# First stage of a two-layer model: rotation on VectorE alone with three groups in flight, norm applied by ScalarE, three PSUM pairs

## The edit

The loops of the stage are written out group by group. ScalarE applies the norm (an activation with a scale and a shift for each tile); GpSimd prepares scale and shift with three operations on 128x4 and no longer rotates. VectorE computes both halves of the rotation of group t-1, adds the biases of group t and takes the statistics of group t+2, interleaved. There are three PSUM pairs where there were two, xn_t has two buffers, and TensorE turns group t+1 between the second and third projection of group t. The load of the first group is issued before the bias and the rotation tables. The core of the diff:

```diff
+    PAIRS = 3
+    BN = 2 * GT + 1
...
-        rstd = ph.sb("rstd", [P, GT])
+        minus = ph.sb("minus", [P, 2, GT])
+        rstd = ph.sb("rstd", [P, 2, GT])
+        shift = ph.sb("shift", [P, 2, GT])
-        xn_t = ph.sb("xn_t", [P, KD, GP])
+        xn_t = ph.sb("xn_t", [P, 2, KD, GP])
-        ps_q = [ph.ps(f"ps_q{i}", [P, 1024]) for i in range(2)]
+        ps_q = [ph.ps(f"ps_q{i}", [P, 1024]) for i in range(PAIRS)]
...
+            def load(t):
+                if t >= 2:
+                    sp.wait_ge(applied, GT * (t - 1))
+                sp.dma_start(x_in[:, t % 2, :, :], x[t * GP:(t + 1) * GP, :].rearrange("(n q) c -> q n c", q=P)).then_inc(x_landed[t % 2], 16)
+
+            load(0)
...
         def _(v):
+            def measure(t):
+                v.wait_ge(x_landed[t % 2], 16 * (t // 2 + 1))
                 for i in range(GT):
+                    v.bn_stats(stats[:, t % 2, i, :], x_in[:, t % 2, i, :]).then_inc(norm, 1)
+            def gather_stats(t):
+                v.wait_ge(norm, BN * t + GT)
+                if t >= 2:
+                    v.wait_ge(roots, 3 * (t - 1))
+                for i in range(GT):
+                    v.bn_aggr(mv[:, t % 2, i, :], stats[:, t % 2, i, :]).then_inc(norm, 1)
+            def add_eps(t):
+                v.wait_ge(norm, BN * t + 2 * GT)
+                v.tensor_scalar(veps[:, t % 2, :], mv[:, t % 2, :, 1], EPS, None, ALU.add).then_inc(norm, 1)
+            def add_bias(t, i):
+                v.wait_ge(projected, t * GT + i + 1)
+                if t >= 2 and i == 0:
+                    v.wait_ge(first_half, 3 * (t - 1))
+                    v.wait_ge(second_half, 3 * (t - 1))
+                ps = ps_q[(t * GT + i) % PAIRS]
+                v.tensor_tensor(qk_raw[:, t % 2, i, :, :, :].rearrange("q h d e -> q (h d e)"),
+                                ps[:, 0:2 * D], bias[:, 0:2 * D], ALU.add).then_inc(biased, 1)
+                v.tensor_tensor(flat(v_sb[:, t * GT + i:t * GT + i + 1, :]), ps[:, 2 * D:C3],
+                                bias[:, 2 * D:C3], ALU.add).then_inc(biased, 1)
+            def cosines(t):
+                v.wait_ge(biased, 2 * GT * (t + 1))
+                if t:
+                    v.wait_ge(first_half, 3 * t)
+                v.tensor_tensor(prod[:, 0, :, :, :], qk_raw[:, t % 2, :, :, :, 0], rotary(t, 0), ALU.mult).then_inc(first_half, 1)
+            def sines(t):
+                v.tensor_tensor(prod[:, 1, :, :, :], qk_raw[:, t % 2, :, :, :, 1], rotary(t, 1), ALU.mult).then_inc(first_half, 1)
+            def subtract(t):
+                v.wait_ge(first_half, 3 * t + 2)
+                v.tensor_tensor(rotated(t, 0), prod[:, 0, :, :, :], prod[:, 1, :, :, :], ALU.subtract).then_inc(first_half, 1)
+            def second_sines(t):
+                if t:
+                    v.wait_ge(second_half, 3 * t)
+                v.tensor_tensor(prod[:, 2, :, :, :], qk_raw[:, t % 2, :, :, :, 0], rotary(t, 1), ALU.mult).then_inc(second_half, 1)
+            def second_cosines(t):
+                v.tensor_tensor(prod[:, 3, :, :, :], qk_raw[:, t % 2, :, :, :, 1], rotary(t, 0), ALU.mult).then_inc(second_half, 1)
+            def add(t):
+                v.wait_ge(second_half, 3 * t + 2)
+                v.tensor_tensor(rotated(t, 1), prod[:, 2, :, :, :], prod[:, 3, :, :, :], ALU.add).then_inc(second_half, 1)
+            for t in range(2):
+                measure(t)
+                gather_stats(t)
+                add_eps(t)
+            v.wait_ge(consts_in, 32)
+            for t in range(N + 1):
+                if t < N:
+                    add_bias(t, 0)
+                if t:
+                    cosines(t - 1)
+                if t + 2 < N:
+                    measure(t + 2)
+                if t:
+                    sines(t - 1)
+                if t < N:
+                    add_bias(t, 1)
+                if t + 2 < N:
+                    gather_stats(t + 2)
+                if t:
+                    subtract(t - 1)
+                    second_sines(t - 1)
+                if t < N:
+                    add_bias(t, 2)
+                if t + 2 < N:
+                    add_eps(t + 2)
+                if t:
+                    second_cosines(t - 1)
+                if t < N:
+                    add_bias(t, 3)
+                if t:
+                    add(t - 1)
...
-            def rotate(t, p):
-                pool.wait_ge(biased.sem, biased.at(t))
-                pool.wait_ge(second_half.sem, second_half.before(t, 1))
-                hold(pool, gate)
-                pool.tensor_tensor(prod[:, 2, :, :, :], qk_raw[:, p, :, :, :, 0], rotary(t, 1), ALU.mult).then_inc(second_half.sem, 1)
-                pool.tensor_tensor(prod[:, 3, :, :, :], qk_raw[:, p, :, :, :, 1], rotary(t, 0), ALU.mult).then_inc(second_half.sem, 1)
-                pool.wait_ge(second_half.sem, second_half.at(t, 2))
-                hold(pool, gate)
-                out = qk_sb[:, bass.ds(t * GT, GT), :].rearrange("q n (h e) -> q n h e", h=H2)
-                pool.tensor_tensor(out[:, :, :, HE:HD], prod[:, 2, :, :, :], prod[:, 3, :, :, :],
-                                   ALU.add).then_inc(second_half.sem, 1)
+            def root(t):
+                pool.wait_ge(norm, BN * (t + 1))
+                if t >= 2:
+                    pool.wait_ge(applied, GT * (t - 1))
+                pool.tensor_tensor(minus[:, t % 2, :], mv[:, t % 2, :, 0], neg_one[:, :], ALU.mult).then_inc(roots, 1)
+                pool.tensor_tensor(rstd[:, t % 2, :], veps[:, t % 2, :], neg_half[:, :], ALU.pow).then_inc(roots, 1)
+                pool.wait_ge(roots, 3 * t + 2)
+                pool.tensor_tensor(shift[:, t % 2, :], minus[:, t % 2, :], rstd[:, t % 2, :], ALU.mult).then_inc(roots, 1)
+            for t in range(N):
+                root(t)
...
+            def turn(t):
+                pe.wait_ge(applied, GT * (t + 1))
+                if t:
+                    pe.wait_ge(xn_t_ready, KD * t)
                 for k in range(KD):
                     for i in range(GT):
+                        mm = pe.transpose(ps_t[k][:, i * P:(i + 1) * P], xn[:, t % 2, i, k * P:(k + 1) * P], ident[:, :])
+                    mm.then_inc(turned, 1)
+            def project(t, i):
+                n = t * GT + i
+                pe.wait_ge(xn_t_ready, KD * (t + 1))
+                if n >= PAIRS:
+                    pe.wait_ge(biased, 2 * (n - PAIRS + 1))
+                for a, b in ((0, 512), (512, C3)):
+                    for k in range(KD):
+                        mm = pe.matmul(ps_q[n % PAIRS][:, a:b], xn_t[:, t % 2, k, i * P:(i + 1) * P], w_t[:, k, a:b],
+                                       start=(k == 0), stop=(k == KD - 1))
+                mm.then_inc(projected, 1)
+            turn(0)
+            for t in range(N):
+                project(t, 0)
+                project(t, 1)
+                if t + 1 < N:
+                    turn(t + 1)
+                project(t, 2)
+                project(t, 3)
+            def apply(t):
+                act.wait_ge(roots, 3 * (t + 1))
+                if t >= 2:
+                    act.wait_ge(turned, KD * (t - 1))
+                for i in range(GT):
+                    nc.scalar.activation(xn[:, t % 2, i, :], x_in[:, t % 2, i, :], ACT.Identity, bias=shift[:, t % 2, i:i + 1],
+                                         scale=rstd[:, t % 2, i:i + 1]).then_inc(applied, 1)
+            def keep(t):
+                if t >= 2:
+                    act.wait_ge(projected, GT * (t - 1))
                 for k in range(KD):
+                    act.wait_ge(turned, KD * t + k + 1)
+                    nc.scalar.copy(xn_t[:, t % 2, k, :], ps_t[k][:, :]).then_inc(xn_t_ready, 1)
+            apply(0)
+            keep(0)
+            apply(1)
+            for t in range(1, N):
+                keep(t)
+                if t + 1 < N:
+                    apply(t + 1)
```

More of the change, by code:

```diff
@@ L241, in phase_qkv @@
         x_in = ph.sb("x_in", [P, 2, GT, D])
-        stats = ph.sb("stats", [P, GT, 6])
-        mv = ph.sb("mv", [P, GT, 2])
-        veps = ph.sb("veps", [P, GT])
-        rstd = ph.sb("rstd", [P, GT])
+        stats = ph.sb("stats", [P, 2, GT, 6])
+        mv = ph.sb("mv", [P, 2, GT, 2])
+        veps = ph.sb("veps", [P, 2, GT])
+        minus = ph.sb("minus", [P, 2, GT])
+        rstd = ph.sb("rstd", [P, 2, GT])
+        shift = ph.sb("shift", [P, 2, GT])
         neg_half = ph.sb("neg_half", [P, GT])
+        neg_one = ph.sb("neg_one", [P, GT])
         xn = ph.sb("xn", [P, 2, GT, D])
-        xn_t = ph.sb("xn_t", [P, KD, GP])
+        xn_t = ph.sb("xn_t", [P, 2, KD, GP])
         qk_raw = ph.sb("qk_raw", [P, 2, GT, H2, HE, 2])
@@ L251, in phase_qkv @@
         ps_t = [ph.ps(f"ps_t{k}", [P, GP]) for k in range(KD)]
-        ps_q = [ph.ps(f"ps_q{i}", [P, 1024]) for i in range(2)]
-        gate = ph.sem("gate")
+        ps_q = [ph.ps(f"ps_q{i}", [P, 1024]) for i in range(PAIRS)]
         w_in_landed = ph.sem("w_in_landed")
```

(88 more changed lines are left out.)

## The computation

```python
x = x + attention(layernorm(x), qkv_w, qkv_b, out_w, out_b)    # block 1
x = x + moe(layernorm(x), ...)                                 # block 2
x = x + delta_attention(layernorm(x), ...)                     # block 3
x = x + soft_moe(layernorm(x), ...)                            # block 4

# attention, first stage:
qkv = x @ qkv_w.T + qkv_b
q, k, v = split(qkv, 3)                    # 16 heads of 16
def apply_rotary(x, emb):                  # on q and on k
    x1, x2 = x[..., ::2], x[..., 1::2]
    sin, cos = emb[..., ::2], emb[..., 1::2]
    return concatenate([x1 * cos - x2 * sin, x1 * sin + x2 * cos])
```

## Where the time went without the edit

| What | us |
|---|---|
| median of 3 runs | 4445.01 |
| the profiled execution / its span | 4455.71 / 4454.0 |
| busy in the span: TensorE, VectorE, ScalarE, GpSimd | 3608.0, 2587.7, 2084.0, 1259.7 |
| first stage, 8 groups: statistics on VectorE (lines 202, 206, 208) | 11.2 + 3.2 + 3.7 |
| first stage: applying the norm on VectorE (line 211) | 11.0 |
| first stage: turns on TensorE (line 363) | 9.2 |
| first stage: projections on TensorE, 512 and 256 columns (line 370) | 75.8 + 37.6 |

### Its profile

One profiled execution on the slowest core, in us unless ns is written; L12 is line 12 of the kernel. 1 busy time (PEld: TensorE's weight loads), 2 busy tenths in 40 slices (PEclk: granted clock), 3 DMA queues, 4 the chain that ended last, 5 costly groups with the idle time before them and its releaser, 6 DMA issues. The chain is left out here.

```text
span 4454.0 us, 116425 instructions
## 1 busy us (share of the span) xinstructions
PE 3608.0 (81%) x41174; PEld 1875.4 (42%) x41175; DVE 2587.7 (58%) x5371; ACT 2084.0 (47%) x3984; POOL 1259.7 (28%) x2460
## 2 busy tenths in 40 slices
PE   6599999999999999743878765704688798699999
PEld 3222222223222322332555533603677565344578
DVE  5588888888888888680212275584255343434333
ACT  0078888888888888521333332303500222343322
POOL 4412222222222221124528552502532233111000
PEclk8799999999999999866989976556855899899999
DMA  1000000000000001534655433344622100420154
GB/s 46 8 7 5 5 6 6 6 5 6 6 6 5 6 6 50 215 103 143 216 164 178 135 99 105 124 139 151 203 72 76 51 5 1 144 76 0 52 184 133
DMA packets 280101, 328.48 MB, mean 74 GB/s; under 512 B 36129, under 2 KB 201249, under 8 KB 279969
## 3 DMA queue, kind: packets, MB, share of 16 engines
q1 hardware_dynamic: 246160, 280.75, 19.8%
q0 software_dynamic: 13328, 37.77, 2.6%
q10 hardware_dynamic: 20480, 8.40, 0.7%
HBM read 181.59 MB, written 135.79 MB: 71 GB/s over the span
## 5 line engine op out<-in xcount | busy, mean ns | idle before, releaser
L867 DVE TENSOR_REDUCE att_maxes<-att_ps_m 128x1 f32<-128x512 f32 x2048 | 1307.4, 685 | 231.6 <-PE att_ps_m L711 224.3
L822 ACT ACTIVATE att_prob<-att_ps_s 128x512 f32<-128x512 f32 x2048 | 1105.3, 600 | 223.1 <-PE att_ps_s L721 210.3
L721 PE MATMUL att_ps_s<-att_q_t,att_k_t 99*128 99x512 bf16 x2048 | 687.2, 386 | 8.7 <-ACT att_prob L822 7.9
L732 PE MATMUL att_ps_o<-att_prob,att_v_h 128*32 128x512 f32 x4096 | 546.4, 605 | 0.7 <-ACT att_prob L822 0.7
L709 PE MATMUL att_ps_m<-att_k_t,att_q_t 48*128 48x512 bf16 x1024 | 399.1, 390 | 16.1 <-DVE att_maxes L867 11.4
L711 PE MATMUL att_ps_m<-z_sb 48*128 48x512 bf16 x1024 | 399.2, 390 | 0.0
L709 PEld LDWEIGHTS att_ps_m<-att_k_t,att_q_t 48*128 48x128 bf16 x1024 | 94.7, 92 | 610.2 <-DVE att_maxes L867 508.1
L620 POOL CAST att_max_parts<-att_neg_max 128x4 bf16<-128x4 f32 x128 | 24.7, 193 | 1155.9 <-DVE att_neg_max L874 1155.9
L1492 DVE TENSOR_TENSOR experts_h<-experts_gs,experts_ps_g 128x128 f32<-128x128 f32 x192 | 55.1, 287 | 446.5 <-ACT experts_gs L1473 446.5
L721 PEld LDWEIGHTS att_ps_s<-att_q_t,att_k_t 99*128 99x128 bf16 x2048 | 157.7, 96 | 281.1 <-ACT att_prob L822 134.5
L1445 PE MATMUL experts_ps_g<-w_gu,experts_x_t 128*128 x768 | 222.0, 413 | 29.7 <-ACT experts_x_t L1469 12.5
(11 more groups left out here) (359 smaller groups left out, 6738.7 us busy)
## 6 DMA issues: line engine op xcount, KB each, us to landing
slots_x<-zeros SPq DMA_DIRECT2D x97, 256.0 KB, 3.3
experts_xs<-slots_x SPq DMA_DIRECT2D x48, 512.0 KB
slots_y<-experts_y SPq DMA_DIRECT2D x48, 512.0 KB
logits_t<-sstat_logit SPq DMA_DIRECT2D x64, 256.0 KB
xf_t<-logits_t SPq DMA_DIRECT2D x8, 2048.0 KB
proj<-comb_pr SPq DMA_DIRECT2D x8, 1600.0 KB
mix_pr<-proj SPq DMA_DIRECT2D x32, 400.0 KB
gram_qk_in<-proj SPq DMA_DIRECT2D x32, 256.0 KB
```

Of the source, the lines that this page charges most:

```text
L721: pe.matmul(ps_s[bank(p, i)][:, :], k_t[0:ROWS, p, tile * P:(tile + 1) * P], q_t[0:ROWS, p, chunk * W:(chunk + 1) * W], start=True, stop=T ...
L732: mm = pe.matmul(ps_o[i * VW:(i + 1) * VW, :], v_h[:, p, group * GK + i, :], prob[:, (j * GK + i) % (RING * GK), :], start=(group == 0), s ...
L822: nc.scalar.activation(prob[:, i % (RING * GK), :], ps_s[bank(p, i)][:, :], ACT.Exp, scale=SCALE).then_inc(expd.sem, 1)
L867: v.tensor_reduce(maxes[:, p, tile, c:c + 1], ps_m[bank(p, i)][:, :], X, ALU.max).then_inc(reduced.sem, 1)
```

## On the chip

The kernel now needs 1.7% less time.

The changed kernel took 4371.31 us, the median of four runs (4369.2 to 4375.51), beside 4449.45 us before in the same comparison. The ratio is 0.9831, with a 95% interval of 0.9819 to 0.9843, so about 70 to 81 us less; 4382 us was forecast, with a range of 4368 to 4402. The profiled execution took 4372.27 us, its span is 4370.5 us.

The account below looks back on a forecast made before the run. VectorE was to bound the first stage at 13.5 us a group, ending it at 132.3 us, 64.6 us less than 196.9 us. Less 1 to 2 us for GpSimd's small operations: 4445 - 63 = 4382 us, range 4368 to 4402 us.

Parts of the forecast that it names:

- charge for GpSimd: Whole kernel: 1 to 2 us taken off the forecast saving for GpSimd's small operations.
- a chain in which TensorE and VectorE wait for each other: First stage before: bound by both engines waiting in turn, not by one engine; the stage ends at 196.9 us.
- What was read as contention: First stage's rotation: VectorE and GpSimd seem to take turns at SBUF; VectorE's second product takes 3.43 us.
- The price: Rotation on VectorE alone: six operations at 1.14 us, 6.8 us for each group.
- 13.5 us for each of seven groups: First stage after: VectorE's bias pairs 4.4 us, rotation 6.8 us and statistics 2.3 us, from 31 us to 125.5 us.
- The rival: First stage: TensorE stays slow, 5.0 us a projection; stage ends at 203 us, kernel 4451 us; within 0.3% had 0.03.
- Everything behind the stage stays: After the first stage: no change in time, since a barrier stands between.

## Review

### Why the prediction came close, and which step missed

The forecast was 4382 us and the kernel took 4371 us, 78 us less than before (70 to 81) where 63 were forecast. Of the 15 us between, 8.7 are the stage, which ended at 123.6 us where 132.3 were forecast, and 1 to 2 are a charge for GpSimd that did not show. The other 5 or so lie behind the stage, and no run shows that the change made them.

**Main cause: TensorE was kept fed.** The prediction said that the stage was bound by a chain in which TensorE and VectorE wait for each other, and that the change would let TensorE run ahead. That held. The stage ended 73.3 us earlier (123.6 us, 196.9 before). Before, TensorE waited 50.6 us in the stage for a bias to free a PSUM pair; after, not at all. Projections that took 104.9 us took 86.0 us, because the granted clock of the stage rose from 0.83 to 0.97 (2.4 GHz is 1): before, TensorE stood still up to 7.9 us at a time and its clock then fell to 1.2 GHz (0.50 to 0.52 from 44 to 50 us); after, from 32 us on, it stood still for about 1 us a group and ran at full clock.

The order of VectorE's instructions is what does it. With the rotation put back into one block and the statistics behind it, and nothing else of the change undone but the third pair (which alone costs 0.5 us of the stage), the stage ended at 187.3 us instead of 124.1. Of these 63 us, 22 came from the late statistics (with the statistics ahead of the block it ended at 165.4), and 41 remained with the block; a third pair takes 19 of the 41 back, and the trace puts the rest on the norm, whose statistics there come behind the fourth bias. The other parts of the change, undone one at a time, cost little of the stage: 6.8 us with a half of the rotation on GpSimd, 8.6 us with the norm on VectorE. The new order in the old kernel, without the rest of the change, was not tried, nor were the earlier turn and the second buffer of the turned input by themselves.

**What was read as contention was real but small.** GpSimd computed half of the rotation beside VectorE. The prediction opened with VectorE's second product taking 3.43 us beside it where the first took 1.22, and priced the six operations on VectorE alone at 1.14 us each. The price held (1.13 us from one start to the next). But GpSimd's removal by itself is not the gain: with the rotation moved to VectorE alone, in the old order, the kernel took 9 us less, and with a half of it given back to GpSimd in the new order 14 us more than the changed kernel (7 us of the stage). Shared, the rotation of a group kept VectorE for 7.8 us (54.70 to 62.53) and GpSimd until 64.81; VectorE alone needs six times 1.13, 6.8 us. The Trainium skill (SBUF — State Buffer, section Who interferes with whom) calls the port pair of the two engines an exclusive lock; the trace agrees: the product of 3.43 us ended at 59.27 us, 1.1 us after the GpSimd operation that had run from 54.75 to 58.19 us, and with a half given back in the new order the products took 3.19 and 2.11 us instead of 1.22.

**The step that missed: 13.5 us for each of seven groups.** It was the sum of VectorE's durations: bias pairs of 0.69 + 0.41 us, six rotation operations at 1.14 us, and 2.3 us of statistics. Five groups took 12.4 us each, the next, without statistics, 11.0, and the last, which has one bias pair less as well, 9.6. Consecutive operations overlap at their ends, so a bias pair takes 0.93 us, not 1.10; and the 2.3 us held an addition of 0.55 us beside GpSimd that takes 0.16 us without it, so the statistics take about 1.7 us. From the first rotation (34.0 us) to the last (116.5 us) it is 82.5 us where 94.5 were forecast: 5.6 us of the difference are the five steady groups, 6.4 us the last two. Against that, the first rotation began 3 us later than forecast, since in the new order it follows the fifth bias and not the fourth. Together the stage ended 8.7 us before the forecast.

**The rival did not come.** It was that TensorE stays at its slower level for the whole stage, which would have given 4451 us. After 32 us no stretch of the stage shows less than the full clock until the projections were done.

**"Everything behind the stage stays" held for this kernel, but not for the reason given.** A barrier stands between, and attention took 1646.1 us against 1645.7. Yet two kernels with other VectorE code in the first stage, the changed one with the norm on VectorE and the old one with three PSUM pairs, took 68 and 84 us more in that same attention stage. VectorE's loop there has 298 instructions; the time from its branch back to the next instruction rose from about 0.3 us to about 2.8 us, and 143 packets of instructions were fetched instead of 74. In the kernel with the norm on VectorE, 60 memsets ahead of VectorE's code took it all away (4450 to 4384 us); the other was not tried with memsets. The prediction had no term for the place of code, and that the changed kernel's loop lies well was luck.

GpSimd's small operations, for which 1 to 2 us were put down, cost VectorE nothing that can be seen; they themselves took 1.10 us instead of 0.20 beside VectorE's rotation.

### What to carry to other kernels

Where two engines each stand idle for some 40% of a stage (TensorE was busy 116 of 197 us here, VectorE 121) and each names the other as what ended its wait, look for the block on one of them that the other has buffers too few to bridge. Dealing its operations between the releases of buffers can be worth far more than moving work to another engine or adding a buffer: here 63 us of the stage, against 9 us for the rotation on one engine in the old order, and for a third PSUM pair 19 us in the old order and 0.5 us in the new one. Bound a new steady state by the times from start to start, not by durations, and count the last groups for themselves. And compare the stages that were not touched: code written out ahead of a loop can move the loop to where each pass fetches its instructions again (143 packets here instead of 74).

### What was not expected of the hardware

The loop of 298 VectorE instructions took about 0.3 us from its branch to the next instruction when 239, 264 or 362 VectorE instructions stood ahead of it in the program, and 2.8 to 3.1 us when it was 302 or 319. In the trace it jumps back 14 times, and each pass then took 4.9 or 6.0 us longer in all (68.1 and 83.7 us over 14). The wait itself is 2.5 us of that; behind it TensorE's granted clock fell to 0.50, from 282 to 288 us in one such pass. The Trainium skill (Runtime: NRT & Kernel Launch, section Instruction fetch mechanics) says that a taken branch whose target isn't in the two pages held must wait for the target's page; the runs agree as far as they go: the wait lies at the branch, the packets fetched nearly double, 74 to 143, and a shift of the code by 60 instructions ends it. Where the pages begin was not tried.

A GpSimd operation on 128x4 took 0.20 us alone and 1.10 us beside VectorE's products, though VectorE's own bias operations, which read one of their two inputs from PSUM, kept their 0.68 us beside a GpSimd operation on SBUF (at 65.1 us in the changed kernel with a half of the rotation given back to GpSimd, whose sum ran from 64.2 us for 3.2 us).
